# Halving the descriptor room of GpSimd's transfers to 8192 bytes a partition in a four-layer graph network kernel

## The chip, the cores and the metric

The kernel runs on one core of one Trainium2 chip. The metric is the device time of one execution in microseconds (us), lower is better. The time before is the median of three runs.

## The reference, cut to what matters

Input are 3125 nodes with 64 features, 100000 edges (`src`, `dst`) and a type of 100 for each edge. Four graph layers follow one another, each added to its input and layer-normed:

```python
edge_index = jnp.stack([src, dst])
x = _layernorm(x + L0(x, edge_index))          # two normalised graph convolutions, log-softmax
x = _layernorm(x + L1(x, edge_index))          # sum of the neighbours, two matrices with relu
x = _layernorm(x + L2(edge_index, edge_type, x))
x = _layernorm(x + L3(x, src, dst))            # one graph convolution, batch norm, elu

def comp_layer(x, edge_index, edge_type, rel, ...):   # L2 calls it twice
    def direction(idx, etype, W):
        row, col = (idx[0], idx[1])
        m = ccorr(x[col], rel_full[etype]) @ W        # circular correlation by Fourier transforms
        m = m * norm[:, None]
        return jax.ops.segment_sum(m, row, num_segments=n)
    out = (direction(first half) + direction(second half) + loop_res) / 3 + bias
    ...
```

Layers L0, L1 and L3 need only sums over neighbours. L2 needs, edge by edge, the row `x[col]` of the edge's far node and the edge's type.

## The kernel before, in words

**The dense layers.** L0, L1 and L3 use a matrix of edge counts between nodes ("adj", 125 partitions), which TensorE, VectorE and ScalarE build from one-hots of the edges (lines 500 to 640), and which is multiplied with the features (line 998). At line 1300 SyncE saves this matrix to HBM (adj_saved, two transfers, 19 MB), during the first dense layer; line 1901 reads it again for L3.

**The sort.** L2 needs the edges in order of their receiving block of nodes. VectorE works out a place for each edge (lines 340 to 403), and GpSimd writes the edges' records of 8 bytes to these places in HBM (`send_records`, line 252): one indirect transfer for each of the 784 columns of 128 edges, 128 rows a transfer. Two calls of it, columns 0 to 95 and 96 to 783, run one straight after the other. **All 784 transfers count up one semaphore, `sent`.** GpSimd has nothing else to do then, and runs beside the building of the matrix and beside L0 and L1.

**The end of the sort.** `make_tables` (line 1606) lets GpSimd wait for `sent` at 16 x 784, and then read all records back into SBUF in two plain transfers (rec_s). VectorE casts them (lines 1665 to 1668), TensorE and ScalarE turn the types, and SyncE stores them (sorted_types, line 1684), behind the stores of the table of features (gather_table, line 1679). Only then does the next stage begin.

**The gathers.** Each of the two `comp_layer` calls gathers 832 tiles of 128 edges with one indirect transfer a tile (`begin_gathers`, line 1426): 128 rows of 256 bytes in the first, of 512 bytes in the second. Four tiles are a group. Room for 16 groups (`DEEP`) is kept in SBUF, and **group g counts up semaphore `gathered[g % 16]`**; from the 17th group on, GpSimd waits until VectorE has multiplied the group 16 before (line 1511). TensorE, VectorE and ScalarE consume the groups in `edge_pass`.

The two loops, lines 247 to 254 and 1421 to 1428:

```python
for c in range(first, past):
    if c % HC == 0:                    # HC = 392: columns of a half of the edges
        pool.wait_ge(ranked.sem, c // HC + 1)
        pool.wait_ge(store.sem, store.base)
    nc.gpsimd.indirect_dma_start(rec_d[c // HC], ..., rec[:, c, :], None).then_inc(sent.sem, 16)
...
for g in range(GROUPS):                # 208 groups of GROUP = 4 tiles, DEEP = 16
    if g >= DEEP:
        pool.wait_ge(mult_done.sem, g - DEEP + 1 + mult_done.base)
    for k in range(GROUP):
        nc.gpsimd.indirect_dma_start(gx[g % DEEP][:, k, :], None, table_d[d], ...
                                     ).then_inc(gathered[g % DEEP].sem, 16)
```

## Time and profile before

| | |
|---|---|
| median of three runs | 3618.2 us (3617.22 to 3618.41) |
| the profiled execution's own time | 3617.51 us |
| its span, first to last instruction | 3615.7 us |
| busy: POOL, DVE, PE, ACT | 2385.9, 2045.3, 1985.0, 1324.7 us |
| mean granted TensorE clock | 0.672 |

The span is one execution on the hardware profiler; 1.8 us of its own time lie around it, and it is 0.7 us under the median. POOL is GpSimd, DVE VectorE, PE TensorE with its weight loads PEld, ACT ScalarE, SP SyncE. The profile's busy time of POOL in an indirect transfer is the writing of its descriptors, not the moving of the data; the data is seen in the rows of the DMA queues, where q0 (software_dynamic) holds GpSimd's transfers and q1 (hardware_dynamic) SyncE's. The chain of waits is followed back from the last instruction to what released each step; "issue" in it is time in which the engine waited for nothing that the profile shows.

### The profile page before, as it was taken

Reading aid. Unit: us, or ns where it says so; the run is one execution under the profiler, and the core shown is the slowest. Engines: PE = TensorE matmul, PEld = TensorE weight load, DVE = VectorE, ACT = ScalarE, POOL = GpSimd, SP = SyncE. Lnnn points to the kernel's source line nnn. Section 1 sums busy time; section 2 is a strip of 40 time slices with the busy share of each in tenths; the row PEclk is TensorE's granted clock in tenths of the full one; section 3 lists DMA queues with packets and bytes.
Section 4 is the critical chain, followed back from the end, with each engine's and each line's share of the span. In section 5 each row is a group of like instructions: output and inputs, shape, how many; then the busy total and the mean of one; then the engine's idle time right before and its main releaser. Section 6 shows DMA issues by size and latency. Waiting matters only on the chain.

```text
span 3615.7 us, 42994 instructions
## 1 busy us (share of the span) xinstructions
PE 1985.0 (55%) x12269; PEld 1534.4 (42%) x12270; DVE 2045.3 (57%) x5268; ACT 1324.7 (37%) x3225; POOL 2385.9 (66%) x2455
## 2 busy tenths in 40 slices
PE   0004777777677565555555555455565555555553
PEld 0002333444333465555555555255555555545321
DVE  5777888885242354444444444377666666666523
ACT  0016666663021343333333333144333343333200
POOL 0177777777777677777777777277777777777300
PEclk9996555555888555555555555688777778877776
DMA  1000000000610222222422222332332432322293
GB/s 35 0 1 1 2 2 2 2 2 8 218 10 4 70 58 53 53 52 53 53 53 53 53 53 41 57 96 80 78 78 79 75 80 78 78 78 77 26 177 50
DMA packets 188975, 191.34 MB, mean 53 GB/s; under 512 B 80863, under 2 KB 160587, under 8 KB 188239
## 3 DMA queue, kind: packets, MB, share of 16 engines
q1 hardware_dynamic: 110243, 104.96, 12.4%
q0 software_dynamic: 78496, 83.60, 11.8%
q8 instruction: 104, 1.70, 0.2%
q14 instruction: 132, 1.08, 0.1%
HBM read 161.27 MB, written 27.09 MB: 52 GB/s over the span
## 4 chain that ended last, share of the span: by engine, by line
POOL 58%; issue 23%; DVE 9%; DMA 3%; SPq 3%; PE 2%; DVEq 1%; ACT 0%; ACTq 0%; PEldq 0%; POOLq 0%
POOL gx L1426 37%; POOL sorted_edges L252 22%; DVE part_prod L1511 2%; SPq L1901 2%; DVE acc L1497 2%; DMA gx<-gather_table,gidx_s 2%; DMA adj_again<-adj_saved 1%; DVE run L384 1%; DVE prod L1521 1%; DVEq L1489 0%; DVE rank L387 0%; PE psum L1834 0%; DVEq L1497 0%; DVE chosen L383 0%; DVE oh_t L1483 0%
## 5 line engine op out<-in xcount | busy, mean ns | idle before, releaser
L1426 POOL DMA_INDIRECT gx<-gather_table,gidx_s x1664 | 1604.6, 964 | 574.3 <-issue 501.9
L1538 PE MATMUL psum<-rel_parts,oh_t 128*128 128x96 bf16 (+1 forms) x4992 | 569.6, 290 | 891.7 <-DVE oh_t L1483 447.2
L252 POOL DMA_INDIRECT sorted_edges<-rec,row_i x784 | 779.3, 994 | 423.8 <-issue 258.2
L1460 ACT ACTIVATE sq_s<-cst,lo_s 128x125 f32<-128x125 f32 x1664 | 527.0, 387 | 1196.1 <-PE psum L1552 1193.2
L1538 PEld LDWEIGHTS psum<-rel_parts,oh_t 128*128 128x128 bf16 x4992 | 462.9, 129 | 970.1 <-DVE oh_t L1483 479.6
L1497 DVE TENSOR_TENSOR acc<-acc,psum 125x64 f32 (+1 forms) x1664 | 420.3, 253 | 548.3 <-issue 279.6
L1552 PE MATMUL psum<-prod,oh_s 128*125 128x64 f32 (+1 forms) x3328 | 689.9, 376 | 22.7 <-DVE prod L1521 22.7
L1511 DVE TENSOR_TENSOR part_prod<-gx,psum 128x256 f32<-128x256 f32 (+1 forms) x832 | 423.9, 551 | 407.3 <-DMA gx<-gather_table,gidx_s 395.9
L1552 PEld LDWEIGHTS psum<-prod,oh_s 128*125 128x125 f32 x3328 | 643.3, 288 | 25.0 <-issue 23.8
L619 PE MATMUL psum<-oh_dst,oh_src 128*125 128x500 bf16 x784 | 418.4, 608 | 144.8 <-DVE oh_dst L575 128.6
L586 DVE TENSOR_TENSOR adj<-adj,psum 125x500 f32 x392 | 260.7, 665 | 77.7 <-issue 72.7
L1464 ACT ACTIVATE oh_s<-sq_s,cst 128x500 f32<-128x500 f32 x416 | 296.1, 712 | 13.6
L619 PEld LDWEIGHTS psum<-oh_dst,oh_src 128*125 128x125 bf16 x784 | 150.2, 192 | 341.7 <-issue 201.3
L575 DVE TENSOR_SCALAR oh_dst<-iota,x 128x500 bf16<-128x500 int16 x784 | 273.3, 389 | 0.0
L537 ACT ACTIVATE sq_src<-cst,x 128x125 bf16<-128x125 f32 x784 | 248.3, 389 | 29.0 <-SPq L187 22.7
L1521 DVE TENSOR_TENSOR prod<-part_prod 128x256 f32<-128x256 f32 (+1 forms) x416 | 229.5, 552 | 0.2
L549 ACT ACTIVATE oh_src<-sq_src,cst 128x500 bf16<-128x500 bf16 x196 | 139.1, 710 | 164.9 <-PE psum L621 164.9
L621 PE MATMUL psum<-oh_blk,oh_src 128*125 128x25 bf16 x784 | 171.8, 219 | 0.0
L621 PEld LDWEIGHTS psum<-oh_blk,oh_src 128*125 128x125 bf16 x784 | 167.6, 214 | 0.0
L998 PE MATMUL psum<-adj,parts 125*128 125x500 bf16 (+1 forms) x525 | 108.9, 366 | 82.7 <-DVEq L187 82.7
L1483 DVE TENSOR_SCALAR oh_t<-tb,cst 128x512 bf16<-128x512 bf16 x416 | 150.8, 363 | 1.2 <-DMA tb<-sorted_types 1.2
L998 PEld LDWEIGHTS psum<-adj,parts 125*128 125x128 bf16 x525 | 49.3, 102 | 136.4 <-issue 92.7
(327 smaller groups left out, 1040.6 us busy)
## 6 DMA issues: line engine op xcount, KB each, us to landing
tb<-sorted_types SPq DMA_DIRECT2D x416, 128.0 KB, 3.2
gx<-gather_table,gidx_s POOLq DMA_INDIRECT x1664, 2.5
adj_saved<-adj SPq DMA_DIRECT2D x1, 17171.9 KB
adj_again<-adj_saved SPq DMA_DIRECT2D x6, 2734.4 KB
sorted_edges<-rec,row_i POOLq DMA_INDIRECT x784
gather_table<-scaled SPq DMA_DIRECT2D x12, 224.0 KB
adj_saved<-adj SPq DMA_DIRECT2D x1, 1993.2 KB
adj_again<-adj_saved SPq DMA_DIRECT2D x6, 317.4 KB
```

What stands on the lines that cost most here:

```text
L252: nc.gpsimd.indirect_dma_start(rec_d[c // HC], bass.IndirectOffsetOnAxis(ap=row_i[:, c:c + 1], axis=0), rec[:, c, :], None).then_inc(sent. ...
L575: ins = v.tensor_scalar(oh_dst[n % DST_RING][:, k, :], iota16[:], nat_key[:, 2 * n + k:2 * n + k + 1], None, ALU.is_equal)
L619: nc.tensor.matmul(psum[0:LO, pair_bank(n):pair_bank(n) + WC], of, oh_dst[n % DST_RING][:, k, :], start=(k == 0), stop=(k == 1), skip_grou ...
L621: mm = nc.tensor.matmul(psum[0:LO, deg_bank + h * BLOCKS:deg_bank + (h + 1) * BLOCKS], of, oh_blk[n // (2 * STEP) % 2][:, n % (2 * STEP) * ...
L1426: nc.gpsimd.indirect_dma_start(gx[g % DEEP][:, k, :], None, table_d[d], bass.IndirectOffsetOnAxis(ap=gidx_s[:, t:t + 1], axis=0),).then_in ...
L1460: sq = nc.scalar.activation(sq_s[:, k, :], iota[:, 0:LO], ACT.Square, bias=lo_s[:, t:t + 1], scale=-1.0)
L1464: nc.scalar.activation(oh_s[g % 4][:], sq_s[:], ACT.Relu, bias=one_col, scale=-2.0).then_inc(oh_s_made.sem, 1)
L1497: link(v.tensor_tensor(to, to, ps_out[g % (BEHIND + 1)][:, k * d:(k + 1) * d], ALU.add))
L1511: mul = v.tensor_tensor(part_prod[:, :, s, :].rearrange("p g (a f) -> p g a f", a=2), gx[g % DEEP][:, :, s * d // 2:(s + 1) * d // 2].rear ...
L1521: v.tensor_tensor(prod[g % (BEHIND + 1)][:], part_prod[:, :, 0, :], part_prod[:, :, 1, :], ALU.add).then_inc(prod_done.sem, 1)
L1538: mm = nc.tensor.matmul(ps_rel[g % RELS_KEPT][:, k * RS:k * RS + W], oh_t[g % (AHEAD + 1)][:, k * P:(k + 1) * P], rel_parts[:, s, :], star ...
L1552: mm = nc.tensor.matmul(ps_out[g % (BEHIND + 1)][:, k * d:(k + 1) * d], oh_s[g % 4][:, k, :], prod[g % (BEHIND + 1)][:, k, :], start=True, ...
```

## The change

It gives the program's constructor a size for the room of descriptors, 8192 bytes a partition, half of what stands without it. No instruction is added, removed or moved; SBUF tiles of the program begin 8192 bytes lower.

```diff
--- before.py
+++ after.py
@@ -2006,7 +2006,7 @@
     import concourse.bacc as _bacc
     from concourse.bass_utils import run_bass_kernel_spmd as _run
 
-    nc = _bacc.Bacc("TRN2", target_bir_lowering=False, num_devices=1)
+    nc = _bacc.Bacc("TRN2", target_bir_lowering=False, num_devices=1, dynamic_dma_scratch_size=8192)
     arrays, aps = {}, {}
     for name, value in {**inputs, **constants()}.items():
         v = np.ascontiguousarray(value)
```

## Rows read from the trace of the kernel before

**Rows 1.** The page's chain that ended last, by engine and by line.

```profile
POOL 58%; issue 23%; DVE 9%; DMA 3%; SPq 3%; PE 2%; DVEq 1%; ACT 0%; ACTq 0%; PEldq 0%; POOLq 0%
POOL gx L1426 37%; POOL sorted_edges L252 22%; DVE part_prod L1511 2%; SPq L1901 2%; DVE acc L1497 2%; DMA gx<-gather_table,gidx_s 2%; DMA adj_again<-adj_saved 1%; DVE run L384 1%; DVE prod L1521 1%; DVEq L1489 0%; DVE rank L387 0%; PE psum L1834 0%; DVEq L1497 0%; DVE chosen L383 0%; DVE oh_t L1483 0%
```

**Rows 2.** Waits of POOL, whole span: line, us in total, times, longest us.

```profile
POOL gx L1426 <- issue: 501.9, 1647, 0.3
POOL sorted_edges L252 <- issue: 258.2, 783, 6.6
...
POOL gx L1426 <- DVE part_prod L1511: 4.6, 15, 0.3
```

**Rows 3.** The longest pieces of the chain, the sort: start us, us, what.

```profile
317.82 2.97 issue
465.29 2.97 issue
612.76 2.97 issue
760.46 2.97 issue
907.79 6.57 issue
...
1063.30 2.97 issue
```

**Rows 4.** Windows from one such gap to the next, line 252 alone: (xcount) of transfers.

```profile
166.00:319.00 153.00, 117.08 (x113) 0.82 0.02 1
319.00:467.00 148.00, 110.34 (x113) 0.63 0.02 2
...
912.00:1065.00 153.00, 114.80 (x113) 0.87 0.45 131
1065.00:1204.00 139.00, 105.71 (x106) 0.79 0.05 7
```

**Rows 5.** Timeline of POOL around the first gap: start us, us, and [idle before].

```profile
314.21 0.95 POOL L252 DMA_INDIRECT sorted_edges<-rec,row_i  x1 [0.30 <-issue]
315.47 0.99 POOL L252 DMA_INDIRECT sorted_edges<-rec,row_i  x1 [0.30 <-issue]
316.77 1.06 POOL L252 DMA_INDIRECT sorted_edges<-rec,row_i  x1 [0.31 <-issue]
320.80 1.00 POOL L252 DMA_INDIRECT sorted_edges<-rec,row_i  x1 [2.97 <-issue]
322.10 0.95 POOL L252 DMA_INDIRECT sorted_edges<-rec,row_i  x1 [0.30 <-issue]
```

**Rows 6.** DMA queue q0 (packets, MB, share) in the window 317.3 to 318.6 us.

```profile
q0 software_dynamic: 32, 0.00, 2.0%
```

**Rows 7.** All DMA queues in the window 318.6 to 320.8 us: no packet of q0.

```profile
DMA packets 1, 0.02 MB, mean 7 GB/s; under 512 B 0, under 2 KB 0, under 8 KB 0
...
q8 instruction: 1, 0.02, 3.1%
```

**Rows 8.** Timeline of POOL, the fifth to seventh gather of the first layer.

```profile
1222.63 0.95 POOL L1426 DMA_INDIRECT gx<-gather_table,gidx_s  x1 [0.30 <-issue]
1223.88 0.94 POOL L1426 DMA_INDIRECT gx<-gather_table,gidx_s  x1 [0.30 <-issue]
1225.13 0.94 POOL L1426 DMA_INDIRECT gx<-gather_table,gidx_s  x1 [0.30 <-issue]
```

**Rows 9.** Timeline of SP: the saving of the matrix.

```profile
934.21 0.85 SPq L1300 DMA_DIRECT2D adj_saved<-adj  x2
```

**Rows 10.** Windows from 166 us, line 252 alone: transfers issued by 982, by 1006 us.

```profile
166.00:982.00 816.00, 610.72 (x616) 0.64 0.09 23
...
166.00:1006.00 840.00, 629.49 (x634) 0.65 0.10 26
```

**Rows 11.** Queue q0 from 166 us to 982, 1006, 1009 and 1012 us, in this order.

```profile
q0 software_dynamic: 18892, 0.64, 1.9%
...
q0 software_dynamic: 19850, 0.67, 2.1%
...
q0 software_dynamic: 20055, 0.68, 2.2%
...
q0 software_dynamic: 20345, 0.69, 2.4%
```

**Rows 12.** Timeline of POOL: the 616th transfer of the sort and the next.

```profile
980.79 0.95 POOL L252 DMA_INDIRECT sorted_edges<-rec,row_i  x1 [0.30 <-issue]
982.04 0.96 POOL L252 DMA_INDIRECT sorted_edges<-rec,row_i  x1 [0.30 <-issue]
```

**Rows 13.** The chain between sort and first gather, in order of time.

```profile
1203.25 2.70 DMA sorted_edges<-rec,row_i
...
1207.12 4.91 DMA rec_s<-sorted_edges
...
1212.06 0.61 DVE typ_f L1665
...
1217.56 0.99 POOL gx L1426
```

**Rows 14.** Timeline of SP: the stores of the feature table, and the types behind them.

```profile
1197.16 17.06 SPq L1679 DMA_DIRECT2D gather_table<-scaled  x28
...
1214.27 1.09 SPq L1684 DMA_DIRECT2D sorted_types<-typ_t  x2
```

## The prediction

> **What bounds the kernel now.** I read the page's chain first. GpSimd is 58% of it, and its two lines are the gathers (37%) and the records of the sort (22%); most of the 23% "issue" is the pause of 0.30 us before each of its transfers [rows 1, 2]. So two stretches stand one behind the other on GpSimd's queue: 784 transfers of the sort, then twice 832 gathers, each about 1.26 us from start to start [rows 5, 8]. A us that GpSimd loses there is lost by the kernel.
>
> Next I looked at GpSimd's waits. The gathers never pause for more than 0.3 us, but the sort has a pause of 6.6 us somewhere [rows 2]. The chain's longest pieces give the places: 2.97 us five times and 6.57 us once [rows 3]. The windows between them tell what they have in common: there are exactly 113 transfers from one to the next, six times over, and the last 106 end without another [rows 4]. An exact count, and no engine or semaphore of the program named as the releaser, is how a room that fills up looks. It holds 113 transfers of the sort and not 114.
>
> What does the 114th wait for? Not for the oldest, which is 145 us old. A transfer makes 32 packets [rows 6]; the last of the 113th are gone by 318.6 us, q0 then holds none until 320.8, and at 320.80 the next one starts [rows 5, 7]. So GpSimd waits until the newest has landed, some 2.2 us past its last packet, and starts with an empty room. In the code all transfers of the sort share one semaphore, so "the oldest has landed" can only be read from the count that the newest completes. I take this for the mechanism; it is inferred, not shown.
>
> **The change, part by part.** No instruction comes, goes or moves, and no tile's address sets any duration that I can see. One thing changes: a room R with 113u <= R < 114u (u one transfer) becomes R/2, between 56.5u and 57u, so 56 transfers. The pauses fall before transfers 56, 112, ... 728 (the first is 0): 13 in place of 6. The 784th place is the readback, which waits for all of `sent` anyway.
>
> *Price of a pause.* It is 2.97 against 0.30 us, so 2.67 us [rows 3, 5]. Before: 5 x 2.67 + 6.27 = 19.6 us. The long one at 907.79 fell beside SyncE's loads; the places move, and none of the new ones falls there (the tenth, before transfer 560, comes at about 915 us). After: twelve at 2.67 = 32.0 us, and one apart.
>
> *The one apart* is the eleventh, before transfer 616. From 934 us SyncE saves the matrix [rows 9], and the sort's packets queue beside it: by 982 us, 616 transfers are issued, but q0 has moved 18892 packets, which is 590 transfers; by 1006 it is 620 of 634; only at 1012 (20345 packets, 636) has it caught up [rows 10, 11]. Before the change no pause falls in this stretch, and the backlog costs nothing. A wait for the newest costs there all that is queued. How far is GpSimd then? Ten pauses are behind it (26.7 us) where before it had five (4 x 2.67 + 6.27 = 16.95), so it is 9.75 us late: the transfer that began at 980.79 begins at 990.5 [rows 12], and the next would be due at 991.8. Being 9.75 us late is being 8 transfers behind, so q0 has moved the 616th when before it had moved 624 (between 620 at 1006 and 627 at 1009 us [rows 11]): at about 1007.7. With the 2.2 us of landing, transfer 616 starts at 1010, 18.2 us after it was due. Bounds: no less than an ordinary pause, 2.67 (backlog gone by then), and no more than the whole backlog, 1012 + 2.2 - 991.8 = 22.4. I take 18.2, read off the rows.
>
> *Sum for the sort:* 32.0 + 18.2 - 19.6 = +30.6 us.
>
> *What of it reaches the end.* Behind the sort stand the readback (4.91 us) and the casts [rows 13]. The other path there, the table of features, ends its stores at 1214.2 us [rows 14], beside that readback; it doesn't wait for the sort and comes no later. So the delay passes on, except that the readback no longer shares the DMA engines with these stores. Its 4.91 us can't fall below the some 2.2 us of a landing; bounds 0 and -2.7, and I take -0.7, near zero, because two whole reads are in it.
>
> *The gathers.* 1664 of them filled the old room 14 times with no pause over 0.3 us [rows 2]; the place where the first of them falls (106 transfers of the sort, two of the readback and five gathers make 113, so the sixth gather) shows 0.30 like its neighbours [rows 8]. They count on 16 semaphores in turn, four transfers each. The oldest of 56 is 14 groups back, and its semaphore is next used 16 groups on, so it is complete and nobody waits. I take 0. Below: nothing. Above: some ns for each time room is won back, which the rows don't resolve; 10 ns at 1664 gathers would be 17 us, and I keep that as the outer end.
>
> **Total:** 3617.5 of the profiled execution + 30.6 - 0.7 = 3647.4; the median is 0.7 us above that execution, so **3648.1 us**, +0.8%.
>
> **The rivals.**
>
> *Shorter pauses (9%).* Part of the 2.67 us may be the clearing of 113 places, and 56 would clear faster. Past the landing nothing in the rows splits it. Against it: the sixth gather should clear over a hundred and shows nothing [rows 8]. With a third less per pause (1.78), it is 12 x 1.78 + 18 - 19.6 - 0.7, +19: 3637.
>
> *The backlog isn't met (7%).* If the queue is nearly empty at the 616th, the eleventh pause costs 2.67 too: 13 x 2.67 - 19.6 - 0.7 = +14.4, 3633. The rows of q0 speak against it: 14 or more transfers are behind at 1006 us [rows 10, 11].
>
> *The gathers begin to pause (7%).* If they escape only because 113 transfers are a long way back, the smaller room stops them 1664 / 56 = 29 times at 2.67: another 77 us, 3725. Against it: a gather's landing is two transfers behind GpSimd, not 56, and they use semaphores in turn.
>
> *No change (4%).* The pause might come from something else that counts to 113, or the size might not reach the code that uses it, or a full room might merely be drained while GpSimd goes on writing: 3618. The gaps of 2.97 us with a silent q0 speak against the last [rows 3, 7]. The Trainium skill, page "Perfetto Trace Analysis", section "DMA Instruction — SWDGE (GPSIMD)", says that DMA engines may begin before the last descriptor is written, above all when more are made than the buffer holds; by that rule alone a small room costs nothing and the time would be 3618. The trace shows it otherwise wherever the room is full of finished transfers of one semaphore.
>
> *Faster (3%).* This is the other side: if each transfer's 0.96 us holds a walk over the places in use, half as many make all 2448 indirect transfers cheaper. It decides from 30 / 2448 = 12 ns a transfer on; with 20 ns it is 30 - 49, about 3599. Against it: the transfer just before a pause, with 112 places in use, takes no longer than the second one after it, 0.95 us at 314.21 and 0.95 at 322.10 [rows 5].
>
> **How the numbers follow.** The forecast has 70%, the rivals 9, 7, 7, 4 and 3. The range runs from 3631, which takes in the backlog not met and the shorter pauses, to 3662: the forecast with its upper bounds is 3618 + 32 + 22.4 - 19.6 = 3653, and some ns in each gather are above that. What is left out is the gathers' pausing, no change and faster, 14%. A measurement of this kernel can tell about 0.2%, 7 us, from nothing. Faster 3%, within 0.2% 4%, slower 93%.
>
> **What would show it.** In the changed kernel's trace, transfers of line 252 should come in runs of exactly 56; 13 pauses, twelve of about 2.97 us, and one between 15 and 23 us that starts at about 991 us and ends near 1010. The first gather should start at about 1247 us in place of 1217.5 [rows 13], the two gather stages should last what they do now, with no pause over 0.3 us, and the busy time of POOL should stay. Runs of 113, or pauses in line 1426, would prove the mechanism wrong; twelve pauses of under 2.5 us would prove the price wrong.

## The result, and the profile after

The changed kernel takes 3655.7 us (median of six runs, 3648.6 to 3657.8), the kernel before 3616.7 (3612.0 to 3618.4, six runs): a ratio of 1.0108, 95% interval 1.0095 to 1.0121, so 39 us slower. The profiled execution of the changed kernel took 3653.0 us, 35.5 us over the one before.

The waits of POOL, whole span (line, us in total, times, longest us):

```profile
POOL gx L1426 <- issue: 499.8, 1640, 0.3
POOL sorted_edges L252 <- issue: 299.5, 783, 33.8
...
POOL rec_s L1606 <- issue: 3.2, 1, 3.2
```

Against [rows 2] the gathers are as they were, and the sort pauses 41.3 us more (299.5 against 258.2). The places, from the longest pieces of the chain (start us, us, what):

```profile
318.60 2.31 issue
392.42 2.30 issue
466.12 2.30 issue
539.59 2.31 issue
613.22 2.30 issue
...
760.64 2.30 issue
834.66 2.30 issue
907.49 5.74 issue
986.39 33.77 issue
1091.16 2.30 issue
1167.31 2.31 issue
```

[Rows 3] had six of these. Here are eleven; two more, of 2.3 us, are too short for that list (before transfers 56 and 448). Windows from one to the next, line 252 alone, show how many transfers lie between (xcount):

```profile
165.00:244.00 79.00, 60.45 (x56) 1.00 0.02 1
244.00:320.00 76.00, 56.10 (x56) 0.96 0.02 1
...
912.00:1000.00 88.00, 56.40 (x56) 0.81 0.69 221
1000.00:1092.00 92.00, 54.23 (x56) 0.87 0.06 8
```

It is 56 everywhere, against 113 in [rows 4]. So there are 13 pauses: eleven of 2.30 us, one of 5.74 and one of 33.77. The last has the saving of the matrix beside it, as the timeline of SP shows (start us, us):

```profile
939.26 0.85 SPq L1300 DMA_DIRECT2D adj_saved<-adj  x2
```

The timeline of POOL has it between these two transfers:

```profile
985.43 0.96 POOL L252 DMA_INDIRECT sorted_edges<-rec,row_i  x1 [0.30 <-issue]
1020.16 0.96 POOL L252 DMA_INDIRECT sorted_edges<-rec,row_i  x1 [33.77 <-issue]
```

And queue q0 moved these packets from 939.2 to 986.4 us, and from 986.4 to 1020.1 us:

```profile
q1 hardware_dynamic: 422, 16.49, 98.7%
q0 software_dynamic: 391, 0.01, 0.9%
...
q0 software_dynamic: 825, 0.03, 2.5%
```

At 32 packets a transfer [rows 6], q0 moves 12 transfers in the first 47 us of the saving and the remaining 26 during the pause. The pause is not all queue, though. From 166 to 1015 us q0 has moved

```profile
q0 software_dynamic: 19712, 0.67, 1.9%
```

which is all 616 transfers issued by then; its last packet goes at 1014.4 us, and GpSimd starts again 5.8 us later, at 1020.16. Last, the chain behind the sort, which answers to [rows 13]:

```profile
1239.55 2.11 DMA sorted_edges<-rec,row_i
...
1241.70 1.98 issue
1243.68 0.58 POOL rec_s L1606
1244.25 4.51 DMA rec_s<-sorted_edges
...
1248.78 0.60 DVE typ_f L1665
...
1254.16 0.98 POOL gx L1426
```

The last transfer of the sort starts 36.3 us later than before (1239.55 against 1203.25), the first gather 36.6 us later, and the end of the span is 35.4 us later. Everything behind the sort only moves. The 36.3 us are +41.3 of pauses, -4.6 of busy time in line 252 (774.7 against 779.3 us, some slow transfers fewer) and -0.4 from an earlier first transfer.

### The profile page after: what moved, and what is told of

Same layout as the page of the kernel before. It is cut to its first block, busy times and chain, and to the rows that moved or that the text cites. A ratio compares the mean times of both kernels' runs of the same rounds, so it can differ in the third digit from the quotient of the medians.

```text
span 3651.2 us, 42994 instructions
## 1 busy us (share of the span) xinstructions
PE 1956.4 (54%) x12269; PEld 1516.0 (42%) x12270; DVE 2046.8 (56%) x5268; ACT 1324.8 (36%) x3225; POOL 2379.9 (65%) x2455
## 3 DMA queue, kind: packets, MB, share of 16 engines
q1 hardware_dynamic: 110243, 104.96, 12.3%
## 4 chain that ended last, share of the span: by engine, by line
POOL 56%; issue 24%; DVE 10%; DMA 3%; SPq 3%; PE 2%; DVEq 2%; ACT 0%; ACTq 0%; PEldq 0%; POOLq 0%
POOL gx L1426 35%; POOL sorted_edges L252 21%; DVE part_prod L1511 3%; SPq L1901 2%; DMA gx<-gather_table,gidx_s 2%; DVE acc L1497 2%; DMA adj_again<-adj_saved 1%; DVE run L384 1%; DVE prod L1521 1%; DVEq L1489 1%; PE psum L1834 0%; DVE rank L387 0%; DVEq L1497 0%; DVE oh_t L1483 0%; PE psum L1823 0%
## 5 line engine op out<-in xcount | busy, mean ns | idle before, releaser
L252 POOL DMA_INDIRECT sorted_edges<-rec,row_i x784 | 774.7, 988 | 464.7 <-issue 299.5
L1538 PE MATMUL psum<-rel_parts,oh_t 128*128 128x96 bf16 (+1 forms) x4992 | 560.0, 288 | 900.7 <-DVE part_prod L1511 453.6
L1538 PEld LDWEIGHTS psum<-rel_parts,oh_t 128*128 128x128 bf16 x4992 | 455.3, 128 | 977.8 <-issue 484.5
L619 PE MATMUL psum<-oh_dst,oh_src 128*125 128x500 bf16 x784 | 401.6, 586 | 163.1 <-DVE oh_dst L575 149.2
```

What stands on the lines that cost most here:

```text
L252: nc.gpsimd.indirect_dma_start(rec_d[c // HC], bass.IndirectOffsetOnAxis(ap=row_i[:, c:c + 1], axis=0), rec[:, c, :], None).then_inc(sent. ...
L619: nc.tensor.matmul(psum[0:LO, pair_bank(n):pair_bank(n) + WC], of, oh_dst[n % DST_RING][:, k, :], start=(k == 0), stop=(k == 1), skip_grou ...
L1538: mm = nc.tensor.matmul(ps_rel[g % RELS_KEPT][:, k * RS:k * RS + W], oh_t[g % (AHEAD + 1)][:, k * P:(k + 1) * P], rel_parts[:, s, :], star ...
```

## The experiments

My theory: when the room is full, GpSimd waits for the newest transfer on the semaphore of some that it must clear (to clear one is to make its place in the room free again). The sort has one semaphore, so that is the newest of all, and the price is what is queued ahead of it. The rivals: the room's size alone sets the cost, whatever the semaphores; or the long pause is chance. All times are set against runs of the kernel before on the same chip. The first four experiments ran on one chip, where it took 3601.2 us, the last four on another, where it took 3600.4; both are some 15 us under the first comparison's 3616.7, so only differences are read.

### Room of 10240 bytes

```diff
-    nc = _bacc.Bacc(..., dynamic_dma_scratch_size=8192)
+    nc = _bacc.Bacc(..., dynamic_dma_scratch_size=10240)
```

> Room of 10240 bytes, all else as in the changed kernel. Theory (a full room makes GpSimd wait for the newest transfer of the sort, since all count on one semaphore; the wait costs about 2.0 to 2.7 us, and more only where packets queue behind the saving of the matrix): half the room held 56 transfers, so this one holds 71. Eleven pauses at 71, 142, ... 781; the eighth (568) comes before the saving starts, the ninth (639) at about 1014 us when the backlog is just gone, at most some us longer. By the pauses of 2.97 us at 113 and 2.30 us at 56 each should be 2.4 to 2.5 us: 11 x 2.2 - 19.6 = +4, so about 3621 us and at most 3627. Rival (the smaller room itself is what costs, in proportion to the number of fills): half way between the two kernels, some 3635 us.

3613.7 us against 3601.2, ratio 1.0039 (1.0025 to 1.0053): +12.5 us, somewhat over the most that the theory allowed, and under the rival's half way (39 / 2 = 19.5 us). Eleven pauses, every 71 transfers. Seven of them are of 2.47 to 2.49 us, as expected. The one at 639, just behind the saving, is 6.72 us, the one at 781 is 2.76 us, and those at 213 and 426 are 3.79 and 4.00 us. A packet of queue q8 (instruction) falls in each of these two and in none of the seven, but one falls in an ordinary pause of the changed kernel too (2.30 us at 613.22), so their cause stays open. Above the usual 0.30 us the eleven add up to 31.3 us, less 19.6 of before is 11.7: the pauses account for the time.

### Room of 12288 bytes

```diff
-    nc = _bacc.Bacc(..., dynamic_dma_scratch_size=8192)
+    nc = _bacc.Bacc(..., dynamic_dma_scratch_size=12288)
```

> Room of 12288 bytes, three quarters of the old one. Theory: 85 transfers, nine pauses, the seventh before transfer 595, at about 958 us, deep in the saving of the matrix; it has to last until the queue is empty, near 1015 to 1020 us, so about 60 us. Eight others at 2.6 us. 8 x 2.3 + 60 - 19.6 = +59: about 3676 us, slower than with 8192 bytes although the room is larger. Rival (the number of fills or the size of the room sets the time): between the two kernels, some 3630 us, and no pause over 35 us.

3638.4 us, ratio 1.0106 (1.0088 to 1.0123), +37.2 us. The chain's longest pieces:

```profile
838.41 2.64 issue
951.76 38.27 issue
1101.26 2.65 issue
```

Nine pauses, and the seventh, before transfer 595, is the long one. The size was less than expected, 38 and not 60 us: only some nine transfers were queued (595 issued, 18750 packets or 586 transfers moved by 951.8 us), and they were through before the saving ended, so here the pause doesn't last until its end. But a room three quarters of the old one costs as much as half of it (+37 and +41 us, the latter from the repetition below), and a room of 10240 bytes, between the two, costs a third of either. The order of sizes is not the order of times; where a pause falls decides. The rival of size alone is out.

### The sort on eight semaphores, old room and half the room

```diff
-        sent = signal("sent")
+        SENTS, RUN = 8, 8
+        sent = [signal(f"sent{u}") for u in range(SENTS)]
...
-                        rec[:, c, :], None).then_inc(sent.sem, 16)
+                        rec[:, c, :], None).then_inc(sent[c // RUN % SENTS].sem, 16)
...
-                            pool.wait_ge(sent.sem, 16 * COLS)
+                            for u in range(SENTS):
+                                pool.wait_ge(sent[u].sem, 16 * RUN * len(range(u, COLS // RUN, SENTS)))
```

> The kernel before (old room) with the sort's transfers counted on eight semaphores, eight transfers on each in turn. Theory (what a full room waits for is the newest transfer on the semaphore of the oldest one): the oldest one's semaphore was last used over 40 transfers ago, so nothing is waited for: no pause in line 252, 19.6 us less than the kernel before, about 3598 us. Rival (a full room waits for everything, whatever the semaphores, and the gathers escape for another reason): pauses at 113, 226, ... as before, 3617 us.

> The changed kernel (8192 bytes) with the sort's transfers counted on eight semaphores, eight transfers on each in turn. Theory: the oldest of 56 counts on a semaphore last used 48 or more transfers ago, and the backlog is at most 26, so no pause, not even beside the saving of the matrix: about 3598 us, the same as with the old room, and 55 us under the changed kernel. Rival (all transfers are waited for): 13 pauses as in the changed kernel, 3655 us.

The waits of POOL with the old room:

```profile
POOL sorted_edges L253 <- issue: 238.6, 783, 0.3
...
POOL rec_s L1608 <- SPq L187: 14.5, 1, 14.5
```

The same with 8192 bytes:

```profile
POOL sorted_edges L253 <- issue: 238.6, 783, 0.3
...
POOL rec_s L1608 <- SPq L187: 11.4, 1, 11.4
```

Not one pause is left in either, not even beside the saving: 238.6 us in 783 gaps is 0.305 us each, and the longest is 0.3. So what a full room waits for hangs on the semaphores. That was the theory's first half. The second of these kernels has its tiles 8192 bytes lower, like the changed one, so where the tiles lie has no cost that shows. The other half of the expectation, 19.6 us less than before, failed: 3602.2 us (ratio 1.0006, 0.9997 to 1.0016) and 3603.3 us (1.0008, 0.9998 to 1.0017) are no different from the kernel before. The timeline of POOL with the old room, from the last transfer of the sort on, begins to say why:

```profile
1180.43 0.96 POOL L253 DMA_INDIRECT sorted_edges<-rec,row_i  x1 [0.30 <-issue]
1195.92 1.16 POOL L1608 DMA_DIRECT2D rec_s<-sorted_edges  x2 [14.53 <-SPq L187]
1220.06 1.00 POOL L1427 DMA_INDIRECT gx<-gather_table,gidx_s  x1 [22.98 <-PEq L187]
```

and beside it that of SP:

```profile
1200.13 16.95 SPq L1681 DMA_DIRECT2D gather_table<-scaled  x28
1217.12 0.85 SPq L1686 DMA_DIRECT2D sorted_types<-typ_t  x2
```

The sort is 22.8 us earlier (its last transfer starts at 1180.43, before at 1203.25), but its readback waits 14.5 us for the stage of the dense layers to end. Behind it the chain goes through the products of the feature table, and VectorE casts the records only when it has finished these:

```profile
1213.25 1.02 DVE scaled L1661 x4
1214.27 0.51 DVE typ_f L1667
```

In the kernel before, VectorE finished the table (line 1659) at 1211.30 and then waited for the readback:

```profile
1212.06 0.59 DVE L1665 CAST typ_f<-rec_s 128x832 f32<-128x832 int16 x1 [0.76 <-DMA rec_s<-sorted_edges]
```

So the two paths were level to 0.8 us before the change. (The table's stores end at 1217.1 us here, at 1214.2 in [rows 14]; the kernel of this section ran where the kernel before takes 15 us less, so these 3 us are not the edit's.) A us more in the sort costs a us; a us less gives nothing beyond the first 0.8. Still, this is the way to have half the room without its price: 8192 bytes with eight semaphores takes 2 us more than the kernel before, which is no difference, and 8192 bytes with one takes 41 us more (below).

### The sort on two semaphores, half the room

Against the kernel with eight semaphores and half the room:

```diff
-        SENTS, RUN = 8, 8
+        SENTS, RUN = 2, 8
```

> The changed kernel (8192 bytes) with the sort's transfers on two semaphores, eight on each in turn. Theory in its exact form (a full room waits for the newest transfer on the semaphore of a transfer that it must clear, not for all): that one is about nine transfers back when the room fills, so it has landed and there is no pause in quiet stretches; only a fill beside the saving of the matrix, where over nine transfers queue, pauses, some 20 to 30 us at about transfer 632. Rival A (it waits for everything in flight): 13 pauses. Rival B (any second semaphore does away with all waiting): no pause at all.

There is a single run, 3607.2 us against 3600.4. The trace has one pause of this kind, and it falls before transfer 632:

```profile
984.44 30.78 issue
```

No other idle time before a transfer of the sort is over 0.31 us. Both rivals are out: it isn't everything in flight that is waited for, and a second semaphore doesn't end all waiting. The run also says which semaphore it is. Transfer c counts on semaphore c // 8 % 2. When the room fills for the first time, before transfer 56, the oldest in it (0) and the one just issued (55) are on the same semaphore, and there is no pause. So GpSimd does not wait for the newest on the oldest one's semaphore. What fits is the semaphore that was last used longest ago: its newest is the ninth back (47), and all up to it are cleared. That leaves eight, so the next fills come 48 transfers apart, and 56 + 12 x 48 is 632. In a quiet stretch the ninth back has landed, beside the saving it has not. The expectation had named this place; that the fills without a pause lie 48 apart is worked out, no row shows it.

### The saving of the matrix issued later, old room, one semaphore

```diff
-            dense(adj_by_node, parts12, parts3, ident_b, left, room, True, False, [w[:, 0, :]], first_post,
-                                    save=keep_adjacency)
+            dense(adj_by_node, parts12, parts3, ident_b, left, room, True, False, [w[:, 0, :]], first_post)
...
-            dense(adj_by_node, parts12, parts3, ident_b, left, room, True, False, [w[:, 1, :]], second_post, second_act)
+            dense(adj_by_node, parts12, parts3, ident_b, left, room, True, False, [w[:, 1, :]], second_post, second_act, save=keep_adjacency)
```

> The kernel before (old room, one semaphore) with the saving of the matrix issued at the second dense product of the first layer in place of the first, some 70 us later. Theory (a pause lasts until the queue is empty, so it is long exactly where it falls beside the saving): the pause at transfer 678, at about 1063 us, which was 2.97 us, now falls in it and lasts some 20 to 30 us; the pause at 565 and the four before stay as they are. The sort ends 20 to 28 us later, and the kernel is 20 to 28 us slower than the one before. Rival (the long pause of the changed kernel came from the smaller room alone): 2.97 us as before, no difference.

3624.2 us, ratio 1.0064 (1.0047 to 1.0081), +23.8 us, with the room as large as ever. SP's timeline shows the saving at its new place:

```profile
1006.65 0.89 SPq L1300 DMA_DIRECT2D adj_saved<-adj  x2
```

and the chain's longest pieces show where it is felt:

```profile
907.19 6.38 issue
1061.74 27.92 issue
```

The pause before transfer 678 goes from 2.97 to 27.92 us, the others stay. The kernel before simply had its six pauses elsewhere.

### Room of 2048 bytes

```diff
-    nc = _bacc.Bacc(..., dynamic_dma_scratch_size=8192)
+    nc = _bacc.Bacc(..., dynamic_dma_scratch_size=2048)
```

> Room of 2048 bytes, an eighth of the old one, all else as in the changed kernel. Theory: 14 transfers fit; 55 pauses at 14, 28, ... 770. By the measured 2.97, 2.65, 2.48 and 2.30 us at 113, 85, 71 and 56 transfers each quiet pause should be 1.81 us (0.0117 us a transfer); two or three fall beside the saving and take until it is nearly over. GpSimd is 60 us late by then, moves some 30 transfers in the 75 us of the saving where it would have issued 60, so that costs 35 to 45 us. 50 x 1.5 + 40 - 19.6 = +95 over the kernel before. The gathers still don't pause, as the oldest of 14 was issued three groups earlier and has landed: their two stages last what they did, 1050 and 1059 us. Rival (a small room costs the gathers too): pauses in line 1426, at least 1664 / 14 = 118 of them at 1.5 us, another 180 us.

3721.3 us, ratio 1.0337 (1.0320 to 1.0354), +120.9 us, over the expected 95. Fourteen transfers fit and there are 55 pauses. POOL's waits:

```profile
POOL gx L1426 <- issue: 503.6, 1653, 0.3
POOL sorted_edges L252 <- issue: 378.0, 783, 38.7
```

A quiet pause in its timeline:

```profile
186.87 0.97 POOL L252 DMA_INDIRECT sorted_edges<-rec,row_i  x1 [1.81 <-issue]
```

The quiet pause is the expected 1.81 us to the digit. Two beside the saving cost 15.81 and 38.75 us, some 54 where 40 were expected, and several others are of 2 to 3 us, so that POOL's idle time in the sort is 119.8 us over that of [rows 2], which is the 120.9 us. The gathers, with a room of an eighth, still never pause: the rival that they suffer in a small room is out down to 14 transfers.

### The changed kernel again

No edit; it is the changed kernel, on the chip of the last four experiments.

> The changed kernel itself, on the chip of these experiments. Theory: 13 pauses, twelve of them of 2.3 us or little more, the one before transfer 616 ending when the saving of the matrix is over, at 1010 to 1020 us, so 25 to 34 us long; 30 to 40 us over the kernel before. If instead the 33.8 us of the first look were a chance event, this pause is nearer 18 us and the difference 20 us.

3641.6 us against 3600.4, ratio 1.0110 (1.0094 to 1.0127), +41.2 us. The two pauses that aren't of 2.3 us:

```profile
907.60 5.93 issue
986.18 32.77 issue
```

So 33.8 us wasn't chance. Set against the start of the saving, the long pauses that had over twenty transfers queued end 80.9 us after it (changed kernel), 81.2 (again), 79.3 (two semaphores) and 83.0 us (saving later), whatever the room. In all four the last packet of q0 goes 75.1 to 75.6 us after that start, in the first three half a us behind the last of the saving. So the queue is emptied when the saving ends. GpSimd then starts again only 4.2 to 7.4 us later, where an ordinary pause of the changed kernel ends 1.5 us after q0's last packet; what takes this time no row shows.

## Why the prediction was right, and where it was not

The forecast was 3648 us, in a range of 3631 to 3662, slower at 93%; measured are 3655.7. The direction and the mechanism were right. That the time fell into the range was in part luck: the one long pause cost 15.3 us more than its term, more than its upper bound allowed, and with that error alone the forecast would have been 3663, outside the range. Cheaper ordinary pauses took most of it back. Its steps:

- **The mechanism** held: a room that holds 113 and then 56 transfers, clearing that waits for the newest transfer on one semaphore, and the saving as the place where this is dear. The eight and the two semaphores turned the inference into something shown.
- **Number of pauses:** 13, every 56, as forecast.
- **Price of a quiet pause:** taken as 2.67 us over the usual 0.30, measured 2.00. The rival "shorter pauses" was right in this: the price falls with the number of transfers in the room. I had thought it unlikely because the sixth gather shows nothing, and a gather is no guide to it. The "2.2 us of a landing" held part of this price: from q0's last packet to the next transfer it is 2.2 us with 113 in the room, but 1.5 with 56 and 1.0 with 14. By the prediction's own sign (twelve pauses of under 2.5 us) the price was wrong.
- **The long one of before would be missed:** it was not. Cheaper pauses bring the tenth forward to 907.5 us, not 915, into the same loads of SyncE, and it takes 5.74 us. The twelve pauses make 11 x 2.00 + 5.44 = 27.4 us where 32.0 were put down.
- **The one apart** is the term that was mis-sized: 33.5 us over the usual where 18.2 were taken and 22.4 was the upper bound. The first step that failed is "8 transfers behind, so q0 has moved the 616th when before it had moved 624". The lead of 8 is GpSimd's, but the queue's backlog starts with the saving, and the saving itself came 5 us later (939.3 against 934.2). (In seven kernels of the experiments it starts between 935.9 and 938.2, so these 5 us can't be put down to the change.) When it starts, 579 transfers are issued in both kernels, and it lets some 12 through in its first 47 us in both. The second is the 2.2 us from the last packet to GpSimd's next transfer, which was 5.8. In parts: GpSimd was due 5.1 us earlier (986.7, not 991.8), the last packet went 6.7 us later (1014.4, not 1007.7), and the end behind it took 3.6 us more. Together these are the 15.3 us.
- **Sum of the sort:** +30.6 forecast, +41.3 of pauses measured, of which the busy time took back 4.6. The two errors in price went against each other.
- **Behind the sort:** -0.7 was taken, +0.3 measured. The readback landed faster as expected (4.51 us in place of 4.91), and so did the last transfer of the sort (2.11 in place of 2.70), but 784 is 14 x 56: the room is full once more when the readback comes, and it pauses 1.98 us where kernels whose room isn't full there show 0.56. I had written that this place costs nothing since the readback waits for the sort anyway.
- **The gathers:** no pause over 0.3 us, from 113 down to 14 transfers. That they escape through their 16 semaphores fits the sort's behaviour on eight; gathers on one semaphore weren't tried, since VectorE could then start on a tile that hasn't landed, so for line 1426 it stays an inference.
- **The rule of the Trainium skill** (page "Perfetto Trace Analysis", section "DMA Instruction — SWDGE (GPSIMD)") on DMA engines that begin before the last descriptor is written gave 3618 us. The measurement decides against that reading here: a full room of finished transfers stops GpSimd, and for 33.8 us where they haven't finished.

What stays open: what the 4 to 7 us are between q0's last packet and GpSimd's next transfer in a pause beside the saving; why clearing has a price per transfer in the sort and none that shows in the gathers; and the pauses of 3.8 and 4.0 us in the kernel with 71.

## What to carry to other kernels

GpSimd's own transfers share a room for descriptors, and a long run of them on one semaphore stops each time it is full, until the newest has landed. Give such a run a few semaphores in turn, so that those to be cleared count on one that was last used long ago; then the room can be halved for nothing. And when pauses come at a fixed count, work out beside which large transfer each falls: moving one costs more than doubling their number. Before hoping for the time of a wait that is taken away, look at whether a second path ends level with it: here 23 us off the sort gave nothing that shows, and 36 us on it cost 35.

## What the runs showed of the hardware that was not expected

The quiet pause is a straight line in the transfers that the room holds: 1.81 us at 14, 2.30 at 56, 2.49 at 71, 2.65 at 85, 2.97 at 113, so 0.0117 us for each and 1.65 us fixed, the usual 0.30 included. The part that grows lies behind the data: from q0's last packet to the next transfer it is 1.0 us at 14, 1.5 at 56 and 2.2 at 113. And it does not go away when everything has already landed: the readback with a full room starts 1.98 us after the last landing at 56 and 1.00 at 14, against 0.56 with a room that isn't full. GpSimd's small packets beside SyncE's of 39 KB (16.49 MB in 422) move at one transfer in about 4 us, 11.7 to 12.3 transfers in the first 47 us of the saving in six kernels, where the same transfers alone keep up with one each 1.26 us.
